# The order of the first transfers in a four-layer transformer kernel

## The diff under test

The load of `x[0]` moves from SyncE's queue to the head of ScalarE's, ahead of the key half of `w_kv`. The loads of `w_q`, the value half of `w_kv` and `w_o` move from ScalarE's queue to SyncE's: `w_q` behind `gains`, the value half behind the masks of batch 0, `w_o` behind the masks of batch 1. Transfers, tiles and semaphores are the same ones.

```diff
@@ block.sync
             load_ctx(0)
             sp.dma_start(ident[:, :], consts["ident"]).then_inc(ident_loaded, 16)
-            load_x(0)
             sp.dma_start(gains[:, :], gains_in).then_inc(gains_loaded, 16)
+            sp.dma_start(w_q[:, :, :], by_k(xw[0]["Wq"])).then_inc(wq_loaded, 16)
             load_masks(0)
+            sp.dma_start(w_kv[:, INNER:], xw[0]["Wkv"][:, INNER:]).then_inc(wv_loaded, 16)
             load_ctx(1)
             load_x(1)
             load_masks(1)
+            load_o(0)
             sp.dma_start(gates_raw[:, :], gates_in.partition_broadcast(P)).then_inc(gates_loaded, 16)
@@ block.scalar
-            def by_k(w):
-                return w.rearrange("(k p) n -> p k n", p=P)
-
-
+            act.dma_start(x[0][:, :, :], x_in[0].rearrange("(t p) d -> p t d", p=P)).then_inc(x_loaded[0], 16)
             act.dma_start(w_kv[:, 0:INNER], xw[0]["Wkv"][:, 0:INNER]).then_inc(wk_loaded, 16)
-            act.dma_start(w_kv[:, INNER:], xw[0]["Wkv"][:, INNER:]).then_inc(wv_loaded, 16)
-            act.dma_start(w_q[:, :, :], by_k(xw[0]["Wq"])).then_inc(wq_loaded, 16)
-            act.dma_start(w_o[:, :, :], by_k(xw[0]["Wo"])).then_inc(wo_loaded, 16)
```

## The computation

```python
def layer0(x, media, media_mask, ...):       # x [4,256,256], media [4,256,128]
    qn = layernorm(x, ln_q_g, ln_q_b)
    q = qn @ Wq * 64 ** -0.5                 # Wq  [256, 1024], 16 heads of 64
    k, v = split(media @ Wkv, 2)             # Wkv [128, 2048]
    sim = where(media_mask, q @ k.T, neg_inf)
    x = x + tanh(attn_gate) * (softmax(sim) @ v) @ Wo    # Wo [1024, 256]
    h = layernorm(x, ln_ff_g, ln_ff_b)
    return x + tanh(ff_gate) * gelu(h @ W1) @ W2
```

## The kernel as it stood

| | before |
|---|---|
| time, median of 3 runs (lowest, highest) | 869.15 us (868.96, 870.24) |
| the profiled execution's own time | 869.78 us |
| its span in the profile | 867.7 us |
| TensorE matmuls busy | 839.0 us (97%) |
| VectorE busy | 520.9 us (60%) |
| ScalarE busy | 424.9 us (49%) |
| share of TensorE in the chain that ended last | 84% |
| mean granted TensorE clock | 0.999 |

### One profiled run, no edit

How to read it: one execution, slowest core, us unless ns; L and a number is a source line. 1 busy time by engine, 2 the same in 40 slices (tenths; PEclk the granted TensorE clock), 3 DMA queues, 4 the chain that set the end, 5 groups by cost and what they waited for, 6 DMA issues and landing times.

```text
span 867.7 us, 16292 instructions
## 1 busy us (share of the span) xinstructions
PE 839.0 (97%) x5854; PEld 640.0 (74%) x5854; DVE 520.9 (60%) x1939; ACT 424.9 (49%) x1077; POOL 90.5 (10%) x178
## 2 busy tenths in 40 slices
PE   6999999999899999999999999999998999999998
PEld 4778777666578888777877777676665788877787
DVE  2877564587644247886347775466766325488751
ACT  3876623434541438756157673232444433467631
POOL 2210020422000000000000101122300000000000
PEclk9999999999999999999999999999999999999999
DMA  8500210500000011002230002113000000200000
GB/s 266 209 2 1 98 49 1 197 2 2 1 2 1 6 62 43 0 15 92 81 122 1 1 1 98 49 68 130 2 2 2 1 1 1 97 2 1 2 1 25
DMA packets 23247, 37.65 MB, mean 43 GB/s; under 512 B 2401, under 2 KB 17329, under 8 KB 23169
## 3 DMA queue, kind: packets, MB, share of 16 engines
q1 hardware_dynamic: 20656, 29.97, 10.1%
q0 software_dynamic: 912, 3.51, 1.1%
q10 hardware_dynamic: 1600, 3.15, 1.1%
HBM read 35.57 MB, written 1.05 MB: 42 GB/s over the span
## 4 chain that ended last, share of the span: by engine, by line
PE 84%; DVE 7%; ACT 4%; issue 2%; DMA 1%; POOL 1%; SPq 0%; ACTq 0%; POOLq 0%; DVEq 0%
PE bank L1058 33%; PE bank L1071 18%; PE bank L965 9%; PE bank L1032 7%; PE bank L1002 6%; PE bank L1047 3%; DVE qc_tmp L1572 3%; PE bank L989 2%; PE bank L1080 2%; ACT probs L1365 2%; PE bank L1120 1%; PE bank L1159 1%; DVE unread L1594 1%; DMA x<-x 1%; ACT probsT L1390 1%
## 5 line engine op out<-in xcount | busy, mean ns | idle before, releaser
L1365 ACT ACTIVATE probs<-masked,negmax 128x256 f32<-128x256 f32 x256 | 127.2, 500 | 30.0 <-DVE negmax L1594 23.6
L1594 DVE CUSTOM_DVE_ANT_0 masked<-bank,media 128x256 f32<-128x256 f32 x256 | 96.0, 421 | 44.2 <-PE bank L965 27.6
L1432 POOL TENSOR_TENSOR rstd<-ms,half 128x1 f32<-128x1 f32 (+1 forms) x60 | 34.6, 576 | 627.0 <-DVE ms L1501 423.7
L1612 DVE TENSOR_SCALAR probs<-probs,rsum 128x256 f32<-128x256 f32 x256 | 79.1, 351 | 4.6
L1390 ACT ACTIVATE probsT<-bank 128x512 f32<-128x512 f32 (+1 forms) x128 | 59.5, 563 | 32.5 <-PE bank L989 32.5
L1058 PE MATMUL bank<-hT,w_gu 128*128 128x256 f32 x320 | 72.8, 382 | 2.0 <-DVE hT L1566 2.0
L1002 PE MATMUL bank<-ident,probs 128*128 128x128 f32 x512 | 70.4, 276 | 0.5 <-ACT qT L1272 0.3
L1002 PEld LDWEIGHTS bank<-ident,probs 128*128 128x128 f32 x512 | 58.0, 141 | 17.1 <-issue 11.8
L1058 PEld LDWEIGHTS bank<-hT,w_gu 128*128 128x128 f32 x320 | 59.8, 190 | 13.6 <-issue 3.3
L965 PE MATMUL bank<-kT,qT 64*128 64x256 f32 x512 | 66.5, 393 | 0.0
L1272 ACT ACTIVATE probsT<-bank 128x512 f32<-128x512 f32 x80 | 44.6, 593 | 34.7 <-PE bank L1002 34.7
(11 more groups left out here) (175 smaller groups left out, 1383.6 us busy)
## 6 DMA issues: line engine op xcount, KB each, us to landing
w<-L_W SPq DMA_DIRECT2D x8, 1024.0 KB, 6.3
w_kv<-L_Wkv SPq DMA_DIRECT2D x6, 512.0 KB, 4.4
w_q<-L_Wq SPq DMA_DIRECT2D x3, 1024.0 KB, 6.9
w_o<-L_Wo SPq DMA_DIRECT2D x3, 1024.0 KB, 5.1
w_gu<-L_v_gate SPq DMA_DIRECT2D x2, 688.0 KB, 4.2
w_gu<-L_l_gate SPq DMA_DIRECT2D x2, 688.0 KB, 5.5
w_gu<-L_v_up SPq DMA_DIRECT2D x2, 688.0 KB, 7.7
w_gu<-L_l_up SPq DMA_DIRECT2D x2, 688.0 KB, 9.3
```

The costliest lines, as they stand in the source:

```text
L1365: last = nc.scalar.activation(probs[:, m % PROBS, t, :], masked[:, m % MASKED, t, :], ACT.Exp, bias=negmax[:, m % SMALL, t:t + 1], scale=-1.0,
L1432: nc.gpsimd.tensor_tensor(rstd[:, s, rows], ms[:, s, rows], half[:, rows], ALU.pow).then_inc(rstd_ready, 1)
L1594: last = nc.vector.tensor_tensor_reduce(out=less, in0=bank_of(step)[:, t * T:t * T + cols], in1=mask, scale=1.0, scalar=BIG, op0=ALU.add, ...
L1612: last = ts(p_t, p_t, rsum[:, m % SMALL, t:t + 1], None, ALU.mult)
```

## Timing with the edit

The kernel needs nearly the same time, 0.37% less.

| | before | after |
|---|---|---|
| time, median of 6 runs (lowest, highest) | 869.69 us (868.96, 871.0) | 866.66 us (866.26, 866.97) |
| ratio after to before, 95% interval | | 0.9963 (0.9952 to 0.9973) |
| the profiled execution's own time | 869.78 us | 866.97 us |
| its span | 867.7 us | 865.1 us |
| TensorE matmuls busy | 839.0 us | 839.6 us |

The change makes the kernel 3.0 us faster (0.37%), where 0.8 us was forecast.

A forecast was written before the change was run, and what follows sets the result against it. TensorE was taken to bound the kernel, so only its first start and the gaps before 13.93 us count. Closed gaps (-0.7 us) and an earlier start (-0.1 us) gave 869.15 - 0.8 = 868.3 us, between 867.1 and 869.9.

The forecast's parts named there:

- The start: First matmul, waiting for the identity, which now competes with x instead of the key weights: slightly earlier start, -0.1 us.
- The key weights cost nothing: Ahead of the key products: moved one place back, the key weights should still land before 8.74 us, costing nothing.
- Both gaps close: TensorE before 13.93 us: waits of 0.47 and some 0.2 us for x close as x lands near 6: -0.7 us.
- The rest shifts with TensorE: Remainder of the program: it shifts with TensorE, which is busy for 97% of the span.
- Query and output weights have slack: Query weights needed at about 15 us, output weights far later; two or three microseconds of delay cost nothing.
- The way to a slower kernel: First queue drains slowly, masks hold VectorE, first scores some 2 us late: 871.0 us; slower by over 0.2%: chance 0.08.

## Afterwards

### Why the prediction fell short: right in direction, a quarter of the size

The main cause of the gain is that the identity matrix and the context, which TensorE needs first, land early: the first matmul starts at 4.87 us instead of 7.57, the key products at 6.13 instead of 8.74, and everything behind shifts with them. With the identity put behind 512 KB of value weights, and the rest of the change kept, the first matmul started at 8.22 us, the kernel took 869.35 us (0.9996 of before, 0.9987 to 1.0005), and the 3.0 us were gone, although the rows of `x` were still early.

**The start was mis-sized; this step failed.** The prediction allowed 0.1 us for an earlier first start, since the identity "now competes with x instead of the key weights". It was 2.7 us. The prediction named the right pair of transfers, but gave no row for the size of the effect: it asked which transfer shares the engines, not how large that transfer's packets are. Between 2.5 and 4 us of the trace, ScalarE's queue moved 59 packets and SyncE's 57 before, 284 and 304 with the change. So the two queues advance by nearly the same number of packets while both are at work, and one packet of the key weights is 4 KB where one of the context or the identity is 512 bytes. With 1 KB rows of `x` first in ScalarE's queue, SyncE's had moved 397 packets and 0.19 MB by 4 us, nearly the context and the identity whole (416 packets), against 62 packets and 0.03 MB before. A part of this, 88 of the 335 packets more, is a head start that SyncE's queue had by 2.5 us in every profile but that of before; its cause is open. The row that would have told the pace was in the trace of before: bytes and packets of each queue in the first 4 us. The run with only the rows moved bears out the effect: the identity was there at 4.38 us. What stands behind the key weights in their queue counts too: with the rows left in place and only the other weights moved away, the identity was there at 6.44 us.

**The key weights cost nothing: right, but they became the next limit.** They were expected before 8.74 us and landed at 6.0. As the start moved up, they ended the wait of the key products, with 0.58 us of idle time of which the copy of the transposed context would have taken 0.47 anyway. With only the rows moved, and all other weights still behind the key weights, these landed at 7.0 us and the kernel took 867.81 us. With only the weights moved it took 867.20 us. So both halves of the change matter: alone they gave 1.7 and 2.3 us against the 869.47 us of before beside them, over half of the gain each, and they overlap.

**Both gaps close, worth 0.7 us: they closed, and it brought 0.06 us.** The rows of `x` landed at 4.3 us (near 6 was forecast) and the transposes waited no more. From the first key product to the second eight the time fell from 5.19 to 4.40 us. But the second eight took 2.46 us instead of 1.73 up to the first query product, which gave 0.73 of the 0.79 us back. TensorE's first matmuls are slow, useful or not: eight key products took 3.75 us, and the same eight 2.00 us when seven unread matmul calls, slow themselves (6.09 us), had run ahead of them. That kernel took 865.77 us, with the first scores 0.96 us earlier, though its real work began 2.3 us later. With the work moved together and forward, more of it fell into the slow stretch. With the identity put late (8.22 us), the same closed gaps were worth 1.02 us. That is more than the 0.7 of the forecast, which counted from the end of the last key product to the start of the transposes (0.47 us); but the end of one matmul in the trace overlaps the start of the next. From start to start it was 4.25 us before (8.74 to 12.99) and 3.57 with no gap (9.38 to 12.95), so that gap alone was 0.68 us.

**The rest shifts with TensorE: right.** From the first scores to the end the eight kernels took 849.3 to 849.7 us.

**Query and output weights have slack: right.** The query weights landed at 9.4 us, 3.6 us ahead of their first use at 12.99. The output weights landed at 16.6 us and were first used at 50.0.

**The way to a slower kernel did not occur.** SyncE's queue with the weights in it was to hold up the masks and the second rows of `x`. The masks were used at 10.68 us (14.16 before), the second rows at 13.25 (16.73 before).

What stays open: why the identity lands at 4.4, 4.8, 5.2 or 5.9 us in four kernels whose queue order is the same up to it and in which SyncE's queue had moved 0.19 or 0.20 MB by 4 us. The first two (the kernel with the unread matmuls, and the change) issue the same transfers in the same order, so 0.4 us of it does not come from the order of the transfers. What is late is the last few of the 416 packets of context and identity: the change had moved all by 4.5 us, the kernel with the value weights put back 409 by 5 us. Each has one profile, so an effect of the later transfers and a difference between executions are not told apart. For the same reason it is likely, and not settled, that the value weights behind the key weights hold these up: put back there, the key weights landed at 6.9 us instead of 6.0 and the kernel took 867.69 us (0.9974, 0.9965 to 0.9984), an interval that overlaps with the change's. With the value weights early in the other queue, ahead of the identity, the key weights landed at 6.7 us, so it need not be their own queue that matters.

### What to carry to other kernels

Ahead of the first matmul, look at what each queue has moved in packets and in bytes: here the small-row transfers that were needed first went slowly beside a queue of long rows (0.03 MB by 4 us, against 0.19), so try short rows first in both queues and the long ones behind. Then ask which operand ends the next wait; here moving one transfer alone was capped by the key weights at 1.7 of 3.0 us. And a gap closed within TensorE's slow first stretch should not be counted at full value: the work behind it may move into that stretch.

### What the runs showed of the hardware

**Slow first matmuls that the granted clock does not show.** Busy time by stretch before (us, busy and count of TensorE, its weight loads, VectorE, ScalarE and GpSimd, then granted clock, DMA share and GB/s):

```profile
9.00:12.50 3.50, 3.50 (x8) 2.26 (x8) 1.43 (x6) 0.60 (x1) 0.55 (x1) 1.00 0.92 295
...
14.00:16.00 2.00, 2.00 (x11) 1.77 (x11) 1.22 (x5) 1.65 (x4) 0.00 (x0) 1.00 0.94 291
```

The granted clock is 1.00 in both, yet eight matmuls of one shape take 3.78 us in the first and 1.89 us from 13.93. That factor of two is what the two levels of the clock, 1.2 and 2.4 GHz, would give; the row of the clock alone would have put the higher level in both. What came first was idleness up to 7.57 us, but for two transposes from then on. With the change TensorE starts at 4.87 us, and the second eight, from 10.53 us on, are still partly slow. The Trainium skill, "TensorE: Matmul & The Clock Gate", section "Part 1: The HAM clock gate (the "warmup" mystery)", says that the array runs at half its clock after idleness and that activity releases it; the durations agree, and so does the run with matmuls ahead of the real work (3.75 to 2.00 us).

**An issue late in a loaded queue takes long.** With most loads in SyncE's queue, the issue of a 2 KB transfer, 0.43 us before, took 3.50 us after:

```profile
7.57 3.50 SPq L889 DMA_DIRECT2D gates_raw<-gates  x1
```

It came 13th in that queue, while earlier ones were still under way; in the five other kernels with these weights in SyncE's queue the same issue took 3.13 to 4.51 us. Before, it was 11th, behind transfers of at most 256 KB. Weights are not needed for it: with only the rows of `x` moved, the 12th issue of SyncE's queue took 2.01 us. It cost nothing that can be seen here: from the first scores on, the kernel took 849.58 us against 849.72. On ScalarE, which computes too, a step behind such an issue would have to wait. That was not tried.
